# Handing two PSUM banks between TensorE and ScalarE by halves in the mixer stage

### What does this kernel compute?

```
xt   = layernorm(layernorm(x)) * ln1_g + ln1_b
beta = xt @ w_in ; rotate, scan with the decay, rotate back, project to h
x1   = xin + sigmoid(xt @ w_gate + b_gate) * h
out  = x + x1 + silu(layernorm(x1) @ w_mlp1 + b1) @ w_mlp2 + b2
```

### Which lines change?

Each of the semaphores `pe_key`, `a_key`, `pe_qt`, `a_qt`, `pe_q` and `a_q` now counts halves: TensorE signals behind each bank, ScalarE evicts that bank when it is full, and TensorE refills it when it has been evicted. The first half of key unit 0 stands ahead of the group's transposition on TensorE, and ScalarE's eviction of the transposed rows (`turned`) stands behind the eviction of that half. In the first group, VectorE computes the rotation angles after the second moments instead of before the first normalisation. No arithmetic changes.

```diff
+        def wait_half(engine, semaphore, n, u, half, back=0):
+            count = KD * ((n - 1) * UNITS + u - back) + half + 1
+            if count > 0:
+                engine.wait_ge(semaphore, count)
...
                     moments(0, xg, n)
                     if between is not None:
                         rest_of(between, 6)
-                    if n == 1:
-                        angles()
                     normalise(0, xin, xg, n)
                     ve.wait_ge(v_norm[0], n)
                     moments(1, xin, n)
                     if between is not None:
                         third(between, 6)
+                    if n == 1:
+                        angles()
                     normalise(1, xh, xin, n)
...
             # ScalarE
                 def key(n, u):
                     l = u % 2
-                    wait_unit(act, pe_key, n, u)
                     wait_unit(act, v_rest, n, u, 2)
                     for m in range(KD):
-                        ins = nc.scalar.activation(full[l][:, m, :], bank[6 + m][:, 0:S2], ACT.Identity, ...)
-                    ins.then_inc(a_key, 1)
-                    wait_unit(act, a_key, n, u)
+                        wait_half(act, pe_key, n, u, m)
+                        nc.scalar.activation(full[l][:, m, :], bank[6 + m][:, 0:S2], ACT.Identity, ...).then_inc(a_key, 1)
+                        if u == 0 and m == 0:
+                            turned(n)
+                    wait_half(act, a_key, n, u, KD - 1)
...
                 def query_turn(n):
-                    act.wait_ge(pe_qt, n)
                     if n > 1:
-                        act.wait_ge(pe_q, n - 1)
+                        act.wait_ge(pe_q, KD * (n - 1))
                     for c in range(KD):
-                        ins = nc.scalar.copy(qt[:, c, :], bank[6 + c][:, 0:GT])
-                    ins.then_inc(a_qt, 1)
+                        act.wait_ge(pe_qt, KD * (n - 1) + c + 1)
+                        nc.scalar.copy(qt[:, c, :], bank[6 + c][:, 0:GT]).then_inc(a_qt, 1)
...
             # TensorE
-                def key(n, u):
+                def key(n, u, halves=range(KD)):
...
-                    wait_unit(pe, a_key, n, u, 1)
-                    if u == 4 and n > 1:
-                        pe.wait_ge(a_qt, n - 1)
-                    if u == 5 and n > 1:
-                        pe.wait_ge(a_q, n - 1)
-                    for m in range(KD):
+                    for m in halves:
+                        wait_half(pe, a_key, n, u, m, 1)
+                        if u == 4 and n > 1:
+                            pe.wait_ge(a_qt, KD * (n - 2) + m + 1)
+                        if u == 5 and n > 1:
+                            pe.wait_ge(a_q, KD * (n - 2) + m + 1)
                         for k in range(KD):
                             ins = nc.tensor.matmul(bank[6 + m][:, 0:S2], ...)
-                    ins.then_inc(pe_key, 1)
+                        ins.then_inc(pe_key, 1)
...
                 def step(n, n_next):
+                    if n == 1:
+                        pe.wait_ge(key_in, 16)
+                    key(n, 0, (0,))
                     pe.wait_ge(v_norm[1], n)
                     earlier(pe, v_out, n)
                     transpose_rows(pe_xt)
-                    if n == 1:
-                        pe.wait_ge(key_in, 16)
-                    key(n, 0)
+                    key(n, 0, (1,))
                     pe.wait_ge(xt_ready, n * 2)
```

More of the change, by code:

```diff
@@ L601, in query_normal @@
                     if n > 1:
-                        ve.wait_ge(pe_qt, n - 1)
+                        ve.wait_ge(pe_qt, KD * (n - 1))
                     for j in range(G):
@@ L726, in next_ctx @@
                     if n_next is not None or j + 2 < G:
-                        wait_unit(g, pe_key, n, 2 * j + 1)
+                        wait_half(g, pe_key, n, 2 * j + 1, KD - 1)
                         g.sem_inc(g_apart, 1)
@@ L773, in key @@
                     l = u % 2
-                    wait_unit(act, pe_key, n, u)
                     wait_unit(act, v_rest, n, u, 2)
                     for m in range(KD):
-                        ins = nc.scalar.activation(full[l][:, m, :], bank[6 + m][:, 0:S2], ACT.Identity,
-                                                   bias=prog.w(f"{LAYERS[l][1]}_bk")[:, m:m + 1])
-                    ins.then_inc(a_key, 1)
-                    wait_unit(act, a_key, n, u)
+                        wait_half(act, pe_key, n, u, m)
+                        nc.scalar.activation(full[l][:, m, :], bank[6 + m][:, 0:S2], ACT.Identity,
+                                             bias=prog.w(f"{LAYERS[l][1]}_bk")[:, m:m + 1]).then_inc(a_key, 1)
+                        if u == 0 and m == 0:
+                            turned(n)
+                    wait_half(act, a_key, n, u, KD - 1)
                     if not (isinstance(n, int) and n == 1 and u < 4):
@@ L790, in query_turn @@
                 def query_turn(n):
-                    act.wait_ge(pe_qt, n)
                     if n > 1:
-                        act.wait_ge(pe_q, n - 1)
+                        act.wait_ge(pe_q, KD * (n - 1))
                     for c in range(KD):
-                        ins = nc.scalar.copy(qt[:, c, :], bank[6 + c][:, 0:GT])
-                    ins.then_inc(a_qt, 1)
+                        act.wait_ge(pe_qt, KD * (n - 1) + c + 1)
+                        nc.scalar.copy(qt[:, c, :], bank[6 + c][:, 0:GT]).then_inc(a_qt, 1)
                 def query_biased(n):
-                    act.wait_ge(pe_q, n)
                     if n == 1:
@@ L804, in query_biased @@
                     for m in range(KD):
-                        ins = nc.scalar.activation(q_full[:, m, :], bank[6 + m][:, 0:GT], ACT.Identity,
-                                                   bias=prog.w("x0_bq")[:, m:m + 1])
-                    ins.then_inc(a_q, 1)
+                        act.wait_ge(pe_q, KD * (n - 1) + m + 1)
+                        nc.scalar.activation(q_full[:, m, :], bank[6 + m][:, 0:GT], ACT.Identity,
+                                             bias=prog.w("x0_bq")[:, m:m + 1]).then_inc(a_q, 1)
                 def query_first(n):
-                    act.wait_ge(a_q, n)
+                    act.wait_ge(a_q, KD * n)
                     if n > 1:
@@ L817, in query_second, with turned @@
                     nc.scalar.copy(q_part[:, 1], q_rest).then_inc(q_part2, 1)
-                def step(n, n_next):
+                def turned(n):
                     act.wait_ge(pe_xt, n)
@@ L823, in step @@
                                          ).then_inc(xt_ready, 1)
+                def step(n, n_next):
                     key(n, 0)
@@ L878, in _ @@
             def _(pe):
-                def key(n, u):
+                def key(n, u, halves=range(KD)):
                     l, s = u % 2, (u // 2) % 2
-                    if l == 0:
+                    if l == 0 and 0 in halves:
                         pe.wait_ge(ctx_in[s], n * (G // 2 * 16) + (u // 4 + 1 - G // 2) * 16)
-                    wait_unit(pe, a_key, n, u, 1)
-                    if u == 4 and n > 1:
-                        pe.wait_ge(a_qt, n - 1)
-                    if u == 5 and n > 1:
-                        pe.wait_ge(a_q, n - 1)
-                    for m in range(KD):
+                    for m in halves:
[4 more added lines that the diff above has]
+                            pe.wait_ge(a_q, KD * (n - 2) + m + 1)
                         for k in range(KD):
@@ L903, in query_turn @@
                     pe.wait_ge(q_norm, n)
-                    pe.wait_ge(a_key, (n + 1) * UNITS - 4 if n < NG else NG * UNITS)
                     for c in range(KD):
+                        if n < NG:
+                            wait_half(pe, a_key, n + 1, 3, c)
+                        else:
+                            wait_half(pe, a_key, NG, UNITS - 1, c)
                         for j in range(G):
@@ L908, in query_turn @@
                                                       qh[:, j, c * P:(c + 1) * P], ident[0:T, 0:T])
-                    ins.then_inc(pe_qt, 1)
+                        ins.then_inc(pe_qt, 1)
                 def query_project(n):
-                    pe.wait_ge(a_qt, n)
+                    pe.wait_ge(a_qt, KD * n)
                     if n == 1:
                         pe.wait_ge(rest_in, 16)
-                    if n < NG:
-                        pe.wait_ge(a_key, (n + 1) * UNITS - 3)
                     for m in range(KD):
+                        if n < NG:
+                            wait_half(pe, a_key, n + 1, 4, m)
                         for k in range(KD):
@@ L920, in query_project @@
                                                    qt[:, k, :], start=(k == 0), stop=(k == KD - 1))
-                    ins.then_inc(pe_q, 1)
+                        ins.then_inc(pe_q, 1)
                 def step(n, n_next):
+                    if n == 1:
+                        pe.wait_ge(key_in, 16)
```

(1 more changed line is left out.)

### What did one profiled run look like?

How to read it: one execution, slowest core, us unless ns; L and a number is a source line. 1 busy time by engine, 2 the same in 40 slices (tenths; PEclk the granted TensorE clock), 3 DMA queues, 4 the chain that set the end, 5 groups by cost and what they waited for, 6 DMA issues and landing times. The chain is left out here.

```text
span 1723.2 us, 30352 instructions
## 1 busy us (share of the span) xinstructions
PE 1503.9 (87%) x11688; PEld 1130.9 (66%) x11688; DVE 789.2 (46%) x2230; ACT 696.6 (40%) x1472; POOL 468.1 (27%) x425
## 2 busy tenths in 40 slices
PE   5989987589888899999999957988699999949987
PEld 3556555266666567888888844655467666638877
DVE  6566562456766432222222226666556666541111
ACT  3453443556566411222222222555655555512322
POOL 1121110001134453666666521111101111102322
PEclk9999998699999999999999978999899999969998
DMA  7333422978786213877788735454567767419995
GB/s 287 122 111 101 149 85 90 151 129 143 123 129 109 78 24 101 199 199 197 199 197 198 196 62 125 77 129 122 98 131 135 123 121 134 78 34 339 326 301 169
DMA packets 252434, 250.78 MB, mean 146 GB/s; under 512 B 116724, under 2 KB 226700, under 8 KB 246796
## 3 DMA queue, kind: packets, MB, share of 16 engines
q1 hardware_dynamic: 210316, 221.13, 51.2%
q0 software_dynamic: 41984, 27.84, 9.5%
HBM read 194.10 MB, written 54.58 MB: 144 GB/s over the span
## 5 line engine op out<-in xcount | busy, mean ns | idle before, releaser
L2709 PE MATMUL cross_ps_score<-cross_q,cross_k 128*128 128x250 f32 x1024 | 223.5, 376 | 0.8 <-DVE cross_q L3129 0.8
L2709 PEld LDWEIGHTS cross_ps_score<-cross_q,cross_k 128*128 128x128 f32 x1024 | 195.4, 191 | 24.0 <-DVE cross_q L3129 1.0
L3138 DVE TENSOR_TENSOR cross_prob<-cross_act_,cross_ps_score 128x250 f32<-128x250 f32 x128 | 53.2, 416 | 268.4 <-ACT cross_act_ L2852 268.4
L3218 POOL DMA_INDIRECT x_sum<-cross_ye,cross_token x64 | 128.6, 2009 | 81.4 <-ACT cross_ye L2858 69.2
L2879 DVE TENSOR_REDUCE cross_nmax<-cross_ps_score 100x2 f32<-100x722 f32 x128 | 111.8, 902 | 66.4 <-PE cross_ps_score L2486 66.1
L1696 ACT ACTIVATE layer_parts<-layer_ps_prob 128x400 f32<-128x400 f32 (+1 forms) x192 | 96.8, 508 | 105.3 <-PE layer_ps_prob L1509 103.1
L2739 ACT ACTIVATE cross_prob<-cross_ps_prob 128x400 f32<-128x400 f32 (+1 forms) x192 | 96.2, 507 | 91.4 <-PE cross_ps_prob L2519 90.5
L2852 ACT ACTIVATE cross_act_<-cross_ps_score 128x250 f32<-128x250 f32 x128 | 48.5, 379 | 167.5 <-PE cross_ps_score L2709 167.5
L2721 PE MATMUL cross_ps_prob<-cross_val,cross_prob 128*125 128x256 f32 x512 | 115.8, 379 | 0.0
L3374 ACT ACTIVATE experts_h<-experts_ps_h,experts_b 128x128 f32<-128x128 f32 x160 | 45.6, 368 | 142.2 <-PE experts_ps_h L3343 142.2
L2721 PEld LDWEIGHTS cross_ps_prob<-cross_val,cross_prob 128*125 128x125 f32 x512 | 93.5, 188 | 12.8
(11 more groups left out here) (422 smaller groups left out, 3011.1 us busy)
## 6 DMA issues: line engine op xcount, KB each, us to landing
experts_w<-in_w SPq DMA_DIRECT2D x40, 1024.0 KB, 7.2
k_stack<-mixer_part SPq DMA_DIRECT2D x32, 541.5 KB, 3.8
cross_k<-in_wg SPq DMA_DIRECT2D x32, 512.0 KB, 4.9
cross_k<-in_wu SPq DMA_DIRECT2D x32, 512.0 KB, 6.8
cross_val<-in_wd SPq DMA_DIRECT2D x32, 512.0 KB
layer_stacks<-k_stack SPq DMA_DIRECT2D x32, 270.8 KB, 5.1
cross_k<-k_stack SPq DMA_DIRECT2D x27, 270.8 KB
mixer_ctx<-in_ctx_t POOLq DMA_DIRECT2D x16, 361.0 KB, 3.5
```

What stands on the lines that cost most here:

```text
L2709: ins = nc.tensor.matmul(ps_pre[m][:, side, 0:CAP], w[s][:, k, m * P:(m + 1) * P], xt[s][:, k, :], start=(k == 0), stop=(k == KD - 1))
L3218: g.indirect_dma_start(prog.x_sum, bass.IndirectOffsetOnAxis(token[:, 2 * e + t:2 * e + t + 1], 0), ye[s][:, t, :], None, compute_op=ALU.a ...
```

### How fast was the old version?

| what | value |
|---|---|
| median of 3 runs | 1724.44 us (1723.13 to 1724.94) |
| profiled execution, its own time | 1725.11 us |
| its span in the profile | 1723.2 us |
| TensorE busy, whole span | 1503.9 us (87%) |
| mixer: last matmul of the projection starts | 293.67 us |
| next stage: first matmul starts | 311.37 us |
| TensorE busy, 84 to 151 us (second group) | 60.38 of 67 us, clock 1.00 |
| TensorE busy, 151 to 219 us (third group) | 61.39 of 68 us, clock 0.97 |
| ScalarE busy, 151 to 219 us | 29.80 us |
| one half's key eviction on ScalarE (`mixer_full`) | 0.556 us, x64 |

### Did it help?

The kernel now needs 1.5% less time.

The changed kernel takes 1695.72 us (median of 4, 1693.73 to 1700.62) against 1723.79 us for the kernel before (median of 4, 1721.2 to 1724.94). The ratio is 0.9848, 95% interval 0.9825 to 0.9871: 28 us, 1.5%, faster. The profiled execution took 1695.78 us, its span 1693.9 us. The next stage's first matmul, the first work that the mixer's end releases on TensorE, starts at 286.62 us instead of 311.37: 24.75 us of the gain lie in the mixer.

What follows compares the result with a forecast made beforehand. TensorE was taken to bound the mixer, standing still only at PSUM hand-overs. Groups two to four (17.5 us), the first group (1 plus 2.5 to 3.5) and the last queries (0.9) sum to about 22.5 us: 1702 us, range 1695 to 1710.

Steps and rivals of the forecast that it cites:

- Groups two to four: Mixer groups two to four: TensorE's waits, 6.6 us of a group, shrink, leaving a gain of 5.5 to 6 us each, say 17.5.
- Half a unit: TensorE's matmuls for half a unit take about 1.25 us, so the eviction hides if ScalarE is there in time.
- About 1 us around the query's turn stays: Around the query's turn, about 1 us of TensorE's waits stays, since its two evictions still come behind a ScalarE cast.
- The start of a group: TensorE's 1.47 us wait for VectorE to empty the output banks shrinks to some 0.2, as a half unit runs in it.
- The next limit: VectorE ends the normalised rows at 178.2 us, where TensorE would arrive more than 4 us sooner; that chain moves up by tenths.
- The first group: VectorE's rows already bind, so the halves give perhaps 1 us; angles no longer delaying the first normalisation give 2.5 to 3.5.
- The last queries: The two hand-overs of the last queries in the mixer give 0.9 us.
- the way to a slower kernel: TensorE's granted clock falls more often; with fourteen more units of 4.36 instead of 2.67 us, about 1726 us.

### Why was the prediction right?

**The main cause.** In groups two to four of the mixer TensorE went from bank to bank by whole units, and stood still for each round trip to ScalarE: waits of 1.10, 1.20, 1.07, 1.20 and 0.57 us a group, and 1.47 us at the group's start for VectorE. Handing on by halves turns the five into 0.30 and 0.75 us. With the hand-over by halves alone, the half unit and the angles put back, the kernel took 1699.95 us, and a group's length (from one group's second MLP product to the next one's, TensorE at full clock) fell from 66.42 to 61.69 us: 4.73 us in each of three groups, 14.2 us of the 24.75 that the mixer lost. With the half unit ahead of the transposition and the moved angles, but without the halves, the kernel took 1712.31 us, and the length fell to 65.20, by 1.22 us. Both together predict 60.47; the changed kernel has 60.48. So the two parts add, and the hand-over is four fifths of the pair.

The mechanism shows in the trace of the changed kernel: an eviction of 0.56 us runs while TensorE spends about 1.2 us on the other half's bank. The change hands on by whole banks, one half in each. The Trainium skill's page "PSUM — Partial Sum Buffer", section "PSUM bank collisions raise a hardware error", has TensorE and another engine collide when they touch the same bank and quadrant at once, and asks for semaphores by bank and quadrant, or more simply by bank. The trace is in keeping with it: evictions of one bank overlap matmuls into the other, and the second half's eviction waits 0.59 us for its own matmuls. No run here let two engines touch one bank at the same time, so a collision is not shown.

**The sum, term by term.** The forecast was 22.5 us of gain and 1702 us; the mixer gave 24.75 and the kernel 28. Without two slow units that the sum left out (below) the mixer gave 21.4.

- Groups two to four, forecast 5.5 to 6 us each and 17.5 in all: 5.94 each where the clock was full in both kernels, 17.8 in all. The size is right, in part by luck. The forecast listed 6.6 us of waits and let 1 and 0.2 of them stay, which leaves 5.4 to gain, not 5.5 to 6; and the listed waits fell by 6.61 - 1.31 = 5.30 us. The other 0.64 us lie in the lengths of the matmul pieces: two units with a wait between them take 2.59 and 2.70 us, in one piece 5.02. That this is the end of a last matmul, which nothing overlaps ahead of a wait, is a reading and not shown. Half a unit was put at 1.25 us as half of 2.67, which is 1.34; the trace has 1.24 from a half's start to the next work, so nothing hung on it.
- "About 1 us around the query's turn stays": 0.30 + 0.75 us stayed, and for the reason given, a cast of 0.80 us on ScalarE ahead of those evictions. The start of a group was to keep 0.2 of 1.47 us and kept 0.26.
- The next limit, VectorE's normalised rows: in the third group they end at 167.75 us and are transposed at 167.81. The forecast warned that TensorE would come more than 4 us sooner; from the start of the state projection to this transposition it takes 24.22 us instead of 29.89, of which 1.68 is a slow unit, so 4.0 us sooner, and the limit just does not bind. More taken from TensorE ahead of this point would be lost unless the rows came earlier too; no run tried it.
- The first group, forecast 1 us from the halves and 2.5 to 3.5 from the angles: 2.83 us in all up to its second MLP product. That is less than the 3.5 to 4.5 of the two terms, and the split was wrong. The halves alone made this group 1.56 us longer. The forecast had said that VectorE's rows already bind here, and they do: the time that TensorE saves ahead of them only lengthens its wait, from 2.4 to 4.2 us, and behind the longer wait the transposition too runs at a granted clock of 0.50 (1.59 us instead of 0.91), which costs 1.33 us with the unit behind it. The angles alone moved the state projection by 1.25 us; the other 1.77 of the 3.02 us in the changed kernel came with the half unit that runs before the rows. In the changed kernel the second transposition comes 3.38 us earlier, and 0.55 of that is lost behind the same long wait.
- The last queries, forecast 0.9 us: their two waits fell by 0.40 (0.98 to 0.58) and 0.45 us (12.39 to 11.94). The whole stretch got 24.75 - 24.02 = 0.73 us shorter, but its projection took 4.80 to 5.70 us in the six traces, so that only the waits tell.
- Left out of the sum: two key units in groups three and four that took 4.36 us at a granted clock of 0.50 and take 2.67 in the changed kernel, 1.68 us each, 3.4 in all. The forecast counted such units only as the way to a slower kernel. This is the term that was missing, and with it the mixer's 24.75 us close: 14.2 + 3.7 + 3.4 + 2.8 + 0.7 = 24.8. That the change is what removed them is not shown.

**The clock.** The changed kernel holds 1.00 from 50 to 260 us, and 0.50 (1.2 GHz) for some 5 us behind the first group's wait of 4.19 us. The Trainium skill's page "TensorE: Matmul & The Clock Gate", Part 1, calls the throttled state the default, which activity releases. This trace agrees: 0.50 behind that wait, and 1.00 again once TensorE had worked on. The kernel before had three slow units behind shorter waits: two behind waits none of which was over 1.20 us, and one of 4.39 us in the first group, just behind a wait of 2.39. The same waits did not always make units slow. With the half unit and the angles moved and the waits left, all three units were fast; with the angles alone moved, the first group's was fast (2.70 us) and the other two were slow (4.09 and 4.30). In the second group the unit behind these waits was fast in all three traces that had them. With four waits a group filled by matmuls that nothing reads, the two of groups three and four were fast and the mixer 3.06 us shorter, all hand-overs as before, but this could be the same chance. So the waits by themselves don't decide, and what does stays open; there is one trace of each kernel.

**The rest, 28 against 24.75 us.** From the next stage's first matmul to the end the six profiled kernels, whose later stages are the same, took 1411.8 us (before), 1407.3 (changed), 1403.3 (halves alone), 1411.6 (half unit and angles), 1409.4 (filled waits) and 1406.3 (angles alone). The changed kernel lies in the middle of this spread, so the 3 us beyond the mixer are not shown to be the change's. The kernel before itself took 1709.52 to 1726.1 us beside the experiments; against its median there, 1719.34 us, the changed kernel's 1695.72 would be 23.6 us shorter. The small parts of the change drown in that spread; only the mixer's own timeline separates them.

### What carries over to other kernels?

Where two engines pass a buffer of two PSUM banks to and fro, signal each bank by itself. Here the wait went where one bank's eviction (0.56 us) ran beside the matmuls into the other (1.2 us), and what was left named the work that stood between two evictions on the evicting engine (casts of 0.80 us). Read the gain from the length of a repeated group at an equal granted clock, not from the total, and list the next limit with its margin: here VectorE's rows, 0.06 us away, and in the first group already what TensorE waits for. Work that needs only early data (half a unit here, the angles) belongs into a wait for late data; it gave 1.2 us per group where there was a wait of 1.47.

### What had not been expected

TensorE's granted clock fell to 0.50 in two groups without a wait over 1.20 us, and not in another group with the same waits; it cost 1.68 us a time. And speeding up TensorE ahead of a wait for another engine made that wait long enough for the clock to fall before it ended: with the hand-over by halves alone the first group's transposition took 1.59 us behind a wait of 4.21 us, and 0.91 behind waits of 2.38 and 2.39 us. The unit behind it is no such sign: it took 4.92 us there, but behind the shorter wait 4.39 in two kernels and 2.70 in two others. The stages behind the mixer varied by 8.5 us between profiles of identical code.
